# Expert rows requested two blocks sooner, and weight preparation moved within the tail and the kv stage

## The edit

Row loads are requested when the block two earlier than before is reached. In the last blocks a query piece is computed on ScalarE ahead of the block's output eviction and not behind it. Two query remainders move to earlier places in VectorE's list. In the kv stage the second half of the value weights moves behind `exponential(1)`; for this the fourth similarity takes bank 0 in place of bank 7, and the attention's first transposes wait for `kv_scaled`.

```diff
--- before.py
+++ after.py
@@ -69,6 +69,7 @@
 
 KV_EPS = 1e-6
 KV_SCALE = N ** -0.5
+SIM_BANKS = (4, 5, 6, 0)
 HEADS = 16
 HD = D // HEADS
 RK = 16
@@ -1078,12 +1079,14 @@
 
         units.u_ps.wait(sp, 2 * units.groups)
         unit_load(sp, g, 4)
+        blocks.stage(sp, STAGED)
+        blocks.stage(sp, STAGED + 1)
         for b in range(BLOCKS):
             u = b + 6
             if u < SHARED + E_:
                 unit_load(sp, g, u)
-            if b + STAGED < BLOCKS:
-                blocks.stage(sp, b + STAGED)
+            if b + STAGED + 2 < BLOCKS:
+                blocks.stage(sp, b + STAGED + 2)
             blocks.store(sp, b)
 
     def gpsimd(pool):
@@ -1165,12 +1168,12 @@
                 blocks.rows_hi(act, b + 2)
             if b + 3 < BLOCKS:
                 blocks.split_gate_up(act, b + 5)
-            blocks.out_ready(act, b)
             if b in (BLOCKS - 3, BLOCKS - 2):
 
                 slot_done(act, g, 2)
                 blocks.turned.wait(act, BLOCKS)
                 att.query_weights_hi(act, b - (BLOCKS - 3))
+            blocks.out_ready(act, b)
 
         act.activation(g["kv_mean"][:], g["kv_sum"][:], ACT.Copy, scale=-1.0 / N).then_inc(g["kv_centre"], 1)
         act.wait_ge(g["kv_centre"], 1)
@@ -1302,8 +1305,8 @@
         att.query_weights_lo(dve, 0)
         att.query_weights_lo(dve, 1)
 
+        att.query_weights_lo(dve, 2)
         att.wo_a_by_heads(dve, bank[:, 4, 0:P])
-        att.query_weights_lo(dve, 2)
         units.acc_r.wait(dve, 2 * T)
 
         def weighted(t):
@@ -1315,9 +1318,10 @@
                 blocks.added.wait(dve, TOP_K * t + k + 1)
 
         for t in range(T):
+            if t == T - 1:
+                att.query_weights_lo(dve, 3)
             weighted(t)
             moments(dve, g, t, statistics(dve, g, t, blocks.added.sem, blocks.added.before + TOP_K * (t + 1)), ln_v)
-        att.query_weights_lo(dve, 3)
 
     return dict(sync=sync, tensor=tensor, scalar=scalar, gpsimd=gpsimd, vector=vector)
 
@@ -1472,8 +1476,9 @@
         def sim(t):
             pe.wait_ge(ot_r, t + 1)
             pe.wait_ge(g["kv_centre"], 2)
-            at_least(pe, att.wu_c, t - 1)
-            pe.matmul(bank[:, 4 + t, :], outT[:, t, :], kvT[:], start=True, stop=True).then_inc(sim_p, 1)
+            if t == 2:
+                pe.wait_ge(att.wu_c, 1)
+            pe.matmul(bank[:, SIM_BANKS[t], :], outT[:, t, :], kvT[:], start=True, stop=True).then_inc(sim_p, 1)
 
         turn(0)
         out(0)
@@ -1499,7 +1504,7 @@
 
         def square(t):
             act.wait_ge(sim_p, t + 1)
-            act.activation(yb[:, t, :], bank[:, 4 + t, :], ACT.Square, scale=KV_SCALE, accum_out=sv[:, t:t + 1])\
+            act.activation(yb[:, t, :], bank[:, SIM_BANKS[t], :], ACT.Square, scale=KV_SCALE, accum_out=sv[:, t:t + 1])\
                .then_inc(sv_r, 1)
 
         def exponential(t):
@@ -1512,7 +1517,6 @@
         normalise(1)
         out(0)
         features(1)
-        att.value_weights_hi(act, 1, bank[:, 6:8, :])
         square(0)
         normalise(2)
         out(1)
@@ -1525,7 +1529,9 @@
         square(2)
         out(3)
         square(3)
-        for t in range(1, T):
+        exponential(1)
+        att.value_weights_hi(act, 1, bank[:, 6:8, :])
+        for t in range(2, T):
             exponential(t)
 
     def gpsimd(pool):
@@ -1564,7 +1570,8 @@
         def scaled(t):
             own = slice(t, t + 1)
             dve.wait_ge(srs_r, t + 1)
-            dve.scalar_tensor_tensor(y[:, t, :], bank[:, 4 + t, :], sr[:, own], gamma[:], ALU.mult, ALU.mult).then_inc(y_r, 1)
+            dve.scalar_tensor_tensor(y[:, t, :], bank[:, SIM_BANKS[t], :], sr[:, own], gamma[:], ALU.mult, ALU.mult)\
+               .then_inc(y_r, 1)
 
         def maximum(t):
             dve.wait_ge(yb_r, t + 1)
@@ -1842,6 +1849,7 @@
         pool.wait_ge(ml["residual"], 1)
 
     def tensor(pe):
+        pe.wait_ge(g["kv_scaled"], T)
         for t in range(T):
             pe.wait_ge(n_r, t + 1)
             for c in range(DC):
```

## What the kernel has to compute

```python
x = x + jnp.tanh(g_xattn[0]) * _L0_xattn_ref(ctx_512, _layernorm(x), ...)     # graph
x = x + jnp.tanh(g_ffn[0])   * _L0_ffn_ref(_layernorm(x), ...)                # experts
x = x + jnp.tanh(g_xattn[1]) * _L1_xattn_ref(_layernorm(x), ctx_512, ...)     # kv
x = x + jnp.tanh(g_ffn[1])   * _L1_ffn_ref(_layernorm(x), ...)                # attention, mlp

# experts: two of eight for each token, and a shared one
g = jnp.einsum('td,edh->teh', x, w_gate); u = jnp.einsum('td,edh->teh', x, w_up)
y = jnp.einsum('teh,ehd->ted', jax.nn.silu(g) * u, w_down)
routed = jnp.einsum('te,ted->td', combine, y)

# kv
kv = k_v @ W_k.T + b_k
out = jnp.einsum('bij,bjd->bid', p, kv)
sim = jnp.einsum('bid,bjd->bij', out, kv) * 512 ** -0.5
sim = (sim - mu) * jax.lax.rsqrt(var + EPS) * ln_gamma + ln_beta
return jax.nn.softmax(sim, axis=-1)
```

## Where the time went without the edit

| what | value |
|---|---|
| time before, median of 3 runs | 424.66 us (422.68 to 426.28) |
| the profiled execution's own time | 428.05 us |
| its span, slowest core (core 4) | 426.3 us |
| spans of the 8 cores | 417.7 to 426.3 us |
| TensorE busy | 314.1 us (74%) |
| VectorE busy | 294.6 us (69%) |
| ScalarE busy | 227.6 us (53%) |
| GpSimd busy | 159.2 us (37%) |
| DMA | 69.93 MB, mean 164 GB/s |

### Profiler output for the unedited kernel

One profiled execution on the slowest core, in us unless ns is written; L12 is line 12 of the kernel. 1 busy time (PEld: TensorE's weight loads), 2 busy tenths in 40 slices (PEclk: granted clock), 3 DMA queues, 4 the chain that ended last, 5 costly groups with the idle time before them and its releaser, 6 DMA issues.

```text
span 426.3 us, 5291 instructions; the slowest of 8 cores (417.7 to 426.3 us)
## 1 busy us (share of the span) xinstructions
PE 314.1 (74%) x1686; PEld 265.9 (62%) x1686; DVE 294.6 (69%) x642; ACT 227.6 (53%) x408; POOL 159.2 (37%) x316
## 2 busy tenths in 40 slices
PE   4400005799999866978858962898598789999996
PEld 2100005378887755756648842697498789999995
DVE  0899998757598956787832869343658865856663
ACT  2799993546446454464457475532058465435520
POOL 4477760427002133433205566803056310422400
PEclk9955556589899998989885596599859898899999
DMA  5999600445795997999214370619830055462001
GB/s 136 320 322 272 206 1 0 149 148 146 257 297 171 308 330 265 310 296 315 91 50 121 100 297 0 216 38 208 185 57 2 2 199 245 149 212 85 2 0 49
DMA packets 18651, 69.93 MB, mean 164 GB/s; under 512 B 3914, under 2 KB 4362, under 8 KB 14730
## 3 DMA queue, kind: packets, MB, share of 16 engines
q1 hardware_dynamic: 15984, 52.07, 39.4%
q0 software_dynamic: 2640, 17.53, 12.7%
HBM read 54.35 MB, written 10.49 MB: 152 GB/s over the span
## 4 chain that ended last, share of the span: by engine, by line
PE 53%; DVE 20%; DMA 8%; issue 6%; ACT 5%; SPq 5%; POOL 2%; ACTq 0%; POOLq 0%; DVEq 0%
PE bank L644 17%; PE bank L674 8%; DVE gr_junk L565 8%; SPq L1738 4%; DMA bl_kept<-rows_by_expert 4%; PE bank L1012 4%; PE bank L965 3%; PE bank L1867 3%; DVE unit_lo L276 3%; PE bank L1961 3%; DMA unit_raw<-in_moe_w,ro_weights_at 3%; PE bank L1946 2%; PE bank L1399 2%; PE bank L1380 2%; PE bank L435 1%
## 5 line engine op out<-in xcount | busy, mean ns | idle before, releaser
L276 DVE TENSOR_TENSOR unit_lo<-unit_raw,unit_hi 128x1024 fp32r<-128x1024 f32 x65 | 87.5, 1378 | 18.7 <-ACT unit_hi L267 13.9
L267 ACT ACTIVATE unit_hi<-unit_raw 128x1024 fp32r<-128x1024 f32 x50 | 50.0, 1050 | 19.6 <-DMA unit_raw<-in_moe_w,ro_weights_at 11.3
L1031 POOL CAST unit_hi<-unit_raw 128x1024 fp32r<-128x1024 f32 x13 | 18.5, 1425 | 76.6 <-PE bank L1012 76.6
L276 POOL TENSOR_TENSOR unit_lo<-unit_raw,unit_hi 128x1024 fp32r<-128x1024 f32 x10 | 24.7, 2471 | 59.4 <-ACT unit_hi L267 59.4
L449 PE MATMUL bank<-ident,gr_sim 128*128 128x128 f32 x32 | 6.3, 390 | 47.4 <-DVE gr_sim L587 47.4
L644 PE MATMUL bank<-ml_xT_hi,unit_hi 128*128 128x256 f32 x128 | 37.2, 290 | 0.0
L644 PE MATMUL bank<-ml_xT_lo,unit_hi 128*128 128x256 f32 x128 | 36.8, 288 | 0.0
L644 PE MATMUL bank<-ml_xT_hi,unit_lo 128*128 128x256 f32 x128 | 36.8, 288 | 0.0
L478 ACT ACTIVATE gr_junk<-gr_sim,gr_mid 128x512 bf16<-128x512 f32 x48 | 34.7, 723 | 4.0 <-POOL gr_mid L520 1.2
L449 PEld LDWEIGHTS bank<-ident,gr_sim 128*128 128x128 f32 x32 | 6.2, 302 | 47.6 <-issue 47.6
L1012 PE MATMUL bank<-unit_hi,bl_hT_hi 128*128 128x512 f32 x30 | 15.6, 520 | 15.9 <-DVE bl_hT_lo L999 15.9
(11 more groups left out here) (339 smaller groups left out, 1008.2 us busy)
## 6 DMA issues: line engine op xcount, KB each, us to landing
unit_raw<-in_moe_w SPq DMA_DIRECT2D x10, 1536.0 KB, 10.1
unit_raw<-in_mlp_w SPq DMA_DIRECT2D x8, 1536.0 KB, 7.7
rows_by_expert<-bl_kept SPq DMA_DIRECT2D x1, 3840.0 KB, 27.4
bl_kept<-rows_by_expert SPq DMA_DIRECT2D x15, 256.0 KB, 9.2
outputs_by_expert<-bl_out SPq DMA_DIRECT2D x15, 256.0 KB, 3.8
at_K<-h_hi SPq DMA_DIRECT2D x8, 256.0 KB, 4.5
unit_hi<-in_values POOLq DMA_DIRECT2D x1, 1056.0 KB, 6.7
unit_lo<-in_values POOLq DMA_DIRECT2D x1, 1056.0 KB, 8.5
```

The lines of the kernel that those rows point to most:

```text
L267: act.activation(g["w_hi"][buffer_of(u)][:, part], raw[:, part], ACT.Copy).then_inc(ready, 1)
L276: return eng.tensor_tensor(g["w_lo"][buffer_of(u)][:, part], g["raw"][raw_of(u)][:, part], g["w_hi"][buffer_of(u)][:, part].bitcast(F32), ...
L1031: pool.tensor_copy(self.g["w_hi"][buffer_of(u)][:, DOWN], self.g["raw"][raw_of(u)][:, DOWN]).then_inc(self.g["d_h"], 1)
```

## On the chip

Run time went down by 1.1%.

The changed kernel takes 420.76 us (median of 18 runs) against 425.64 us for the kernel before in the same session. The ratio is 0.9892 (95% interval 0.987 to 0.9914), so the change saves 4.6 us, with a range of 3.7 to 5.5 us. The profiled execution of after took 422.76 us, with a span of 421.0 us on its slowest core (core 3). In some executions, the profiled ones of before, of the query pieces alone and of the head copies first among them, the cores of one die show a lower granted clock and the time is longer: ratios and the times of the experiments leave such executions out, and spans are not subtracted here. The same stretch of work is compared instead, as the median of the eight cores of each trace.

What follows compares the result with a forecast made beforehand. Transfers were taken to bound the expert blocks, ScalarE's serial order the tail, GpSimd the kv stage. 2 + 1.8 + 0.5 + 0.4 = 4.7 us, taken from 424.66, gave 420.0 us, range 414.5 to 424.5.

Steps and rivals of the forecast that it cites:

- The query piece: Tail, ScalarE: with the piece ahead of the eviction, the last hidden eviction starts near 219.3, not 221.07; gain 1.8 us.
- The query remainder: Moved before the head copies, it lets the first normalisation start sooner; GpSimd had waited only 0.53 us: gain 0.5 us.
- The rows: Expert blocks: asking two blocks sooner removes TensorE's 5.2 us wait; only DMA idle time, 2.6 us, can be won; counted 2 us.
- The kv stage: Value weights leave ScalarE's chain for a later gap; GpSimd paces the stage, waiting only 0.38 us for ScalarE: gain 0.4 us.

## Looking back

### Why the time fell by 4.6 us: the main cause forecast at half its size, one term with the wrong sign, the sum close by luck

**The main cause** is ScalarE's order in the last two blocks. Putting the query piece ahead of the block's output eviction, alone in the kernel before, gave 424.11 us against 428.28 us (ratio 0.9899, interval 0.9866 to 0.9932), where the whole change gives 0.9892. The stretch from the last row transpose of the blocks to the first transpose of the kv stage fell from 29.2 to 25.2 us by this part alone; with this part alone put back in the changed kernel it was 28.9 us again. Of that kernel's time only two executions tell, 423.6 and 428.2 us against 428.5, which decides nothing.

**The query piece: mechanism right, size too small.** The forecast was 1.8 us, by which the hidden eviction starts sooner. TensorE's idle ahead of the last down product fell from 3.65 to 1.60 us, by 2.05 us, which agrees in the main. The clock came on top, which the forecast had only in its range, so that this part was worth 4.0 us in the stretch. Behind 3.65 us of idle (core 4 of before) the granted clock fell from 1.00 to 0.50, the down product took 2.9 us and the output-weight product behind it 6.8 us; behind 1.60 us of idle (core 3 of after) it stayed at 1.00, and they took 1.7 and 3.6 us. The output-weight product was that slow on six of the eight cores before and on none after. The Trainium skill says in "TensorE: Matmul & The Clock Gate", section "What's actually happening", that a gate passes half or all of the clock, by how busy the engine has lately been; the trace agrees, with 0.50 and 1.00. With transposes put into the idle and nothing else moved, the clock stayed at 1.00 through the last down product, and the same stretch was 1.9 us shorter (27.3 us); the time of that kernel was 0.9985 of before, with an interval from 0.9942 to 1.0029, so the share of the clock in the total is shown by stretches only.

**The query remainder: the step that failed.** VectorE's copies of the output-weight product by heads (the head copies) used to stand ahead of a query remainder; the change puts the remainder first. This was forecast to be worth 0.5 us, since the first normalisation would start sooner and GpSimd had waited 0.53 us for it. But the normalisation did not end last. On six of the eight cores of before the first kv transposes started with no idle behind the value-weight product on TensorE, which itself waits for the head copies. At the slow clock the remainder therefore gained nothing: with the query piece put back behind the eviction in the changed kernel, the first kv transposes came 16.1 us behind the last down product (its fourth matmul), as before the change. On core 4 of before the output-weight product ended at 231.5 us, and by then the remainder would have been done. With the product ending sooner (3.6 us and not 6.8 us long, on core 3 of after), the remainder is what holds the copies up: VectorE waits 4.74 us for its query piece, TensorE 4.02 us for the copies, and the kv transposes follow the value-weight product with no idle on all eight cores. With the head copies put first again the first kv transposes came 0.6 us sooner (14.6 against 15.2 us behind the same matmul), and now they did wait for the normalisation (2.13 us on core 4). The term is 0.6 us of loss, not 0.5 of gain.

**The rows: mechanism right, the 2 us read from one core and not shown.** The forecast was that the wait for rows goes, that waits for weights follow, and that only the transfers' idle time can be won. TensorE's waits for rows inside the blocks (from 121 us on) did go, on every core. Eight kernels were profiled, four with the rows requested late, as before, and four with early requests. Over the four with late rows these waits were 2.6 us a core in the mean; ScalarE's waits for weights were 15.2 us there and 16.5 us in the four with early rows, so about half of the wait was only exchanged. That leaves some 1.3 us. Before 121 us, at the first rows, both kinds of trace show some wait (0.6 us in the mean with late rows, 0.8 us with early ones). The 2 us came from DMA engines that were idle for 12% of 22 us, but that was core 4 of before alone: its other seven cores had them 95 to 99% busy in that stretch. In the times the early rows alone gave 2.1 us by two executions, and beside the other parts it stays open (ratio without them 0.9935, interval 0.9881 to 0.999). From 145 to 165 us the transfers ran at 322 GB/s on core 4 of before and at 331 GB/s on core 3 of after. "DMA: Bandwidth & Descriptors" of the Trainium skill gives under "Specifications" about 358 GB/s as a core's limit towards memory; the trace stays under it with its DMA engines busy throughout.

**The kv stage: about as forecast.** Taking the value weights off ScalarE's chain was put at 0.4 us, because GpSimd paces that stage. From the first kv transposes to the first key product of the attention it took 30.0 us before and 29.7 us after, and 29.7 to 30.0 us in the other kernels that have this part: 0 to 0.3 us. GpSimd still waited 0.85 us for ScalarE at the last variance, as the similarity it needs comes late from TensorE.

Added up, the traces give 4.0 us for the query piece, 0.6 us of loss for the remainder, 0 to 0.3 us for the kv stage and some 1.3 us for the rows, 4.7 to 5.0 us; 4.6 us (3.7 to 5.5) were measured, and 4.7 us were forecast. That the forecast came so close is luck, as its errors cancel: with the clock left out the query piece was 2.2 us too small, the remainder was 1.1 us too large, and the rows perhaps 0.7 us.

### What to carry to other kernels

Before moving an instruction behind a wait, ask what the other parts of the same change do to that wait: a place that is free at the slow clock can be in the way at the fast one. Count on starting a chain sooner only where the trace shows that the next stage waits for it, and look at all cores before taking one core's idle share for a gain. Shortening an idle of TensorE is worth more than its length where it decides at which clock the following products run, so read the granted clock on both sides of each idle. In a stretch where the transfers hardly rest, asking sooner for one operand exchanges part of one wait for another, here about half.

### What had not been expected of the hardware

The value-weight product (32 matmuls of 128x64) ran at a granted clock of 0.50 and took 7.06 us before and after, although TensorE's idle ahead of it differed (1.10 us on core 4 of before, 4.02 us on core 3 of after). With the head copies first, it followed the output-weight product, busy for 3.50 of 3.50 us at a clock of 1.00, by only 1.10 us:

```profile
211.70:215.20 3.50, 3.50 (x33) 3.49 (x31) 0.65 (x1) 2.03 (x4) 0.38 (x1) 1.00 0.20 75
216.40:223.40 7.00, 7.00 (x32) 6.86 (x32) 4.69 (x9) 6.13 (x12) 5.75 (x6) 0.50 0.60 168
```

So here the clock fell without a long idle, behind 32 matmuls of 16 columns each. Why stays open.
